# Two graph layers on one core: x scaled ahead of the residual sum, three edge tiles compared on ScalarE, weight splits reordered

### What is the reference?

```python
def _L0_gnn_ref(x, edge_index, W, b, diffusion_weights):
    h = x @ W + b
    row, col = (edge_index[0], edge_index[1])
    adj = adj.at[row, col].set(1.0)
    adj = adj.at[col, row].set(1.0)
    adj = adj + jnp.eye(N, dtype=h.dtype)
    row_sum = adj.sum(axis=1, keepdims=True)
    adj = adj / jnp.maximum(row_sum, 1.0)
    out = diffusion_weights[0] * h
    cur = h
    for i in range(STEPS):            # 3
        cur = adj @ cur
        out = out + diffusion_weights[i + 1] * cur
    return jax.nn.relu(out)

def _gcn_conv(x, W, b, src, dst, norm, n):
    msgs = x[src] * norm[:, None]
    agg = jax.ops.segment_sum(msgs, dst, num_segments=n)
    return agg @ W + b
...
    # second layer: edges plus self loops, norm = dinv[src] * dinv[dst]
    x = _gcn_conv(x_all, W1, b1, src, dst, norm, n)      # 512 -> 2048
    z = jax.nn.relu(x)
    z = _gcn_conv(z, W2, b2, src, dst, norm, n)          # 2048 -> 512
    zk = z.reshape(n, K, DELTA)                          # 8 groups of 64
    nrm = jnp.sqrt(jnp.sum(zk * zk, axis=2, keepdims=True))
    zk = zk / jnp.maximum(nrm, 1e-12)
...
    h = jnp.maximum(_layernorm(x, axis=-1), 0.0)
    x = x + _L0_gnn_ref(h, edge_index, L0_gnn_W, L0_gnn_b, L0_gnn_diffusion_weights)
    h = jnp.maximum(_layernorm(x, axis=-1), 0.0)
    x = x + _L1_gnn_ref(h, 10, 0, edge_index, 0, L1_gnn_W1, L1_gnn_b1, L1_gnn_W2, L1_gnn_b2)
```

### What does the change do?

VectorE compares 31 tiles (two groups of one tile first) and ScalarE three: (column - edge) squared, then relu(1 - that). The product of count tiles takes these in after tiles 6, 11 and 25. ScalarE multiplies x by the row sum ahead of the last node copy; VectorE takes max(bank, 0) and adds the scaled x, the second norm's epsilon is scaled to match, and GpSimd multiplies by the reciprocal ahead of the output. ScalarE's copies of weight chunks move: of unit 2 two stay ahead of the second norm and two go behind the feature copies, those of units 3 and later follow in the hidden loop, two per tile. Half of the output is normalized in two wide passes instead of eight narrow ones, and three stores are issued from SyncE, one from ScalarE.

The diff, with declarations of names left out:

```diff
@@ -62,8 +62,15 @@
     PER = D // P
     assert ET % 2 == 0 and NT == 2
 
-    GROUPS = [2] * 2 + [4] * ((ET - 10) // 4) + [2] * ((ET - 4 - (ET - 10) // 4 * 4) // 2)
-    assert sum(GROUPS) == ET
+    ACT_AFTER = [6, 11, 25]
+    AT = len(ACT_AFTER)
+    VT = ET - AT
+    GROUPS = [1, 1, 2] + [4] * ((VT - 7) // 4) + [2, 1]
+    assert sum(GROUPS) == VT
+
+    def place(q):
+        return q + sum(a < q for a in ACT_AFTER)
+
     ONEHOTS = 16
     HALF = D // 2
     ZR = 3
...
@@ -156,19 +165,22 @@
             z_sb[:, 0, k * NT * NG:(k + 1) * NT * NG].rearrange("p (h t g) -> p h t g", h=2, t=NT) for k in range(6))
         tiny = sb("tiny", [P, 1])
         floor_scale = sb("floor_scale", [P, NT])
+        act_square = bias2[:].bitcast(BF16).rearrange("p (k s n) -> p k s n", s=2, n=N)
+        act_onehots = [temp[:, 0, :].bitcast(BF16).rearrange("p (k s n) -> p k s n", s=2, n=N),
+                       root_bc[:].bitcast(BF16).rearrange("p (k s n) -> p k s n", s=2, n=N)]
         deg_root = sb("deg_root", [P, NT])
         ps = [ctx.enter_context(nc.psum_tensor(f"bank{i}", [P, 512], F32)) for i in range(8)]
 
 
         ps_count = [ps[0], ps[1]]
         ps_h0t = [ps[2], ps[3]]
-        ps_bias1 = ps[6][:, 0:HT]
+        ps_bias1 = ps[4][:, N:N + HT]
         ps_q = [ps[4], ps[5]]
         ps_tr = [ps[6], ps[7]]
         ps_srs = [ps[2], ps[3]]
         ps_b = [ps[6], ps[7]]
         ps_deg = ps[3][:, 0:N]
-        ps_root = ps[2][:, 0:N]
+        ps_root = ps[4][:, 0:N]
         ps_bq = [ps[0], ps[1]]
 
         ps_agg = [ps[2], ps[3], ps[6], ps[7]]
...
@@ -286,9 +298,12 @@
                 if u == RAW - 1:
                     sp.dma_start(bias1_rows[:], b1.rearrange("(j p) -> j p", p=P)).then_inc(bias1_in, 16)
                     sp.dma_start(bias2[:], b2.partition_broadcast(P)).then_inc(bias2_in, 16)
-            for k, t, parts in ((1, 0, NG // 2), (0, 0, ADDS)):
-                sp.wait_ge(part_done[k][t], parts)
-                sp.dma_start(out_rows[t][:, halves[k]], work[:, t, halves[k]]).then_inc(stored, 16)
+            sp.wait_ge(part_done[0][0], ADDS)
+            sp.dma_start(out_rows[0][:, halves[0]], work[:, 0, halves[0]]).then_inc(stored, 16)
+            sp.wait_ge(part_done[1][0], ADDS)
+            sp.dma_start(out_rows[0][:, halves[1]], work[:, 0, halves[1]]).then_inc(stored, 16)
+            sp.wait_ge(part_done[0][1], ADDS)
+            sp.dma_start(out_rows[1][:, halves[0]], work[:, 1, halves[0]]).then_inc(stored, 16)
             sp.wait_ge(stored, 16 * NT * len(halves))
 
         @block.gpsimd
...
@@ -316,7 +331,7 @@
                                         wt_hi[:, slot[u], c, :].bitcast(F32), ALU.subtract).then_inc(lo_done[u], 1)
 
             pool.wait_ge(counted, ET)
-            pool.wait_ge(poly_lo_done, NT)
+            pool.wait_ge(r_wt_done, 1)
             for c in range(DT):
                 split_lo(1, c)
...
@@ -342,7 +357,12 @@
                 for c in range(DT):
                     split_lo(u, c)
 
+            pool.wait_ge(x1_positive_done, NT)
+            for t in range(NT):
+                nc.gpsimd.tensor_scalar(x_sb[:, t, :], x_sb[:, t, :], r_inv[:, t:t + 1], None,
+                                        ALU.mult).then_inc(x1_done, 1)
             at = halves[0]
+            pool.wait_ge(x1_done, NT)
             pool.wait_ge(scaled_done, NG // 2)
             nc.gpsimd.tensor_tensor(work[:, 0, at], temp[:, 0, at], x_sb[:, 0, at],
                                     ALU.add).then_inc(part_done[0][0], ADDS)
...
@@ -361,6 +381,21 @@
 
             act.wait_ge(ones_done, 1)
             nc.scalar.activation(ready[:], ones_r[:, 0:1].bitcast(F32), ACT.Abs_reciprocal_sqrt).then_inc(table_ready, 1)
+            act.wait_ge(edges_in, 32)
+            nc.scalar.activation(minus_edge[:], edge_i[:, :, VT:ET], ACT.Copy, scale=-1.0).then_inc(minus_edge_done, 1)
+
+            def act_onehot(first, end, part):
+                act.wait_ge(minus_edge_done, 1)
+                act.wait_ge(column_done, 1)
+                for k in range(first, end):
+                    for s in range(2):
+                        nc.scalar.activation(act_square[:, k - first, s, :], column[:], ACT.Square,
+                                             bias=minus_edge[:, s, k:k + 1]).then_inc(act_square_done, 1)
+                act.wait_ge(act_square_done, 2 * end)
+                nc.scalar.activation(part, act_square[:, 0:end - first], ACT.Relu, bias=1.0,
+                                     scale=-1.0).then_inc(act_onehot_done, end - first)
+
+            act_onehot(0, 2, act_onehots[0])
             for t in range(NT):
                 act.wait_ge(x_in[t], 16)
                 nc.scalar.activation(work[:, t, :], x_sb[:, t, :], ACT.Copy,
...
@@ -379,13 +414,15 @@
             nc.scalar.activation(var_eps[:], square_total[:], ACT.Identity, bias=eps[:],
                                  scale=1.0 / D).then_inc(var_done, 1)
             for t in range(NT):
+                if t == 0:
+                    act_onehot(2, AT, act_onehots[1])
                 act.wait_ge(h0t_ps_done, t + 1)
                 nc.scalar.activation(h0t[:, :, t * P:(t + 1) * P], ps_h0t[t][:].rearrange("p (c n) -> p c n", n=P),
                                      ACT.Copy).then_inc(h0t_done, 1)
+            act.wait_ge(counted, ET)
+            nc.scalar.activation(count_b[:, 0, :], ps_count[0][:, 0:N], ACT.Copy).then_inc(count_done[0], 1)
             for c in range(DT - 1):
                 split_hi(1, c)
-            act.wait_ge(counted, ET)
-            nc.scalar.activation(count_b[:, 0, :], ps_count[0][:, 0:N], ACT.Copy).then_inc(count_done[0], 1)
 
             def q_hi(t):
                 act.wait_ge(rstd_done, 1)
...
@@ -427,48 +464,47 @@
             act.wait_ge(bq_written, 1)
             for t in range(NT):
                 nc.scalar.activation(ps_bq[t][:], bias0, ACT.Copy, scale=r_wt[:, t:t + 1]).then_inc(bq_seeded, 1)
+            act.wait_ge(s_done, NT)
+            for t in range(NT):
+                nc.scalar.activation(x_sb[:, t, :], x_sb[:, t, :], ACT.Copy,
+                                     scale=row_sum[:, t:t + 1]).then_inc(x_scaled, 1)
             q_hi(1)
+            act.wait_ge(deg_root_done, 1)
+            for t in range(NT):
+                nc.scalar.activation(root_eye[:, t, :], ident, ACT.Copy,
+                                     scale=deg_root[:, t:t + 1]).then_inc(root_eye_done, 1)
             for c in range(2):
                 split_hi(2, c)
-            act.wait_ge(deg_root_done, 1)
-            for t in range(NT):
-                nc.scalar.activation(root_eye[:, t, :], ident, ACT.Copy,
-                                     scale=deg_root[:, t:t + 1]).then_inc(root_eye_done, 1)
-            for c in range(2, DT):
-                split_hi(2, c)
-
-            for t in range(NT):
-                act.wait_ge(bq_ps_done, t + 1)
-                nc.scalar.activation(ps_bq[t][:], ps_bq[t][:], ACT.Relu,
-                                     scale=r_inv[:, t:t + 1]).then_inc(relu_done, 1)
-            act.wait_ge(root_ps_done, 1)
-            nc.scalar.activation(root_bc[:], ps_root, ACT.Copy).then_inc(root_bc_done, 1)
-            act.wait_ge(bias1_ps_done, 1)
-            nc.scalar.activation(bias1[:], ps_bias1, ACT.Copy).then_inc(bias1_done, 1)
+
             for t in range(NT):
                 act.wait_ge(minus_mean2_done, t + 1)
                 nc.scalar.activation(temp[:, t, :], x_sb[:, t, :], ACT.Square, bias=minus_mean2[:, t:t + 1],
                                      accum_out=square_total2[:, t:t + 1]).then_inc(x1_squared, 1)
-            for t in range(NT):
+
+            def h1_hi(t):
                 act.wait_ge(scale2_done, t + 1)
                 act.wait_ge(x1_positive_done, t + 1)
                 nc.scalar.activation(node_hi[:, t, :], ps_bq[t][:], ACT.Copy,
                                      scale=scale2[:, t:t + 1]).then_inc(h1_hi_done, 1)
+
+            h1_hi(0)
+            act.wait_ge(root_ps_done, 1)
+            nc.scalar.activation(root_bc[:], ps_root, ACT.Copy).then_inc(root_bc_done, 1)
+            h1_hi(1)
+            act.wait_ge(bias1_ps_done, 1)
+            nc.scalar.activation(bias1[:], ps_bias1, ACT.Copy).then_inc(bias1_done, 1)
             act.wait_ge(q_lo_done, NT)
             act.wait_ge(root_bc_done, 1)
             act.wait_ge(bias1_done, 1)
             for j in range(2):
                 nc.scalar.activation(ps_z[j][:, 0:N], root_bc[:], ACT.Copy,
                                      scale=bias1[:, j:j + 1]).then_inc(z_first_seeded, 1)
-            for c in range(2):
-                split_hi(3, c)
-            for c in range(2, DT):
-                split_hi(3, c)
             for c in range(DT):
                 act.wait_ge(agg_ps_done, c + 1)
                 nc.scalar.activation(feat_hi[:, c, :], ps_agg[c][:, 0:N], ACT.Copy).then_inc(agg_hi_done, 1)
-            for c in range(DT):
-                split_hi(4, c)
```

(125 more changed lines are left out.)

### Where does the old version spend its time?

One profiled execution on the slowest core, in us unless ns is written; L12 is line 12 of the kernel. 1 busy time (PEld: TensorE's weight loads), 2 busy tenths in 40 slices (PEclk: granted clock), 3 DMA queues, 4 the chain that ended last, 5 costly groups with the idle time before them and its releaser, 6 DMA issues.

```text
span 90.7 us, 1564 instructions
## 1 busy us (share of the span) xinstructions
PE 79.3 (88%) x542; PEld 67.5 (74%) x542; DVE 47.3 (52%) x117; ACT 50.5 (56%) x116; POOL 48.0 (53%) x50
## 2 busy tenths in 40 slices
PE   5989999999999592999999999999999999999000
PEld 3657985465578381999999999999999999998000
DVE  5799975899275970764431344313442111116990
ACT  2389745869399889995653366520154101145570
POOL 6000690299564599999999999999300000000030
PEclk9999999999999999999999999999999999999955
DMA  1789902997079802938365000000000000000015
GB/s 20 125 335 403 382 23 42 346 395 268 0 192 399 329 12 46 379 57 321 129 246 217 0 0 7 0 0 0 0 0 7 0 0 0 0 0 0 0 45 187
DMA packets 6374, 11.14 MB, mean 123 GB/s; under 512 B 720, under 2 KB 1248, under 8 KB 6368
## 3 DMA queue, kind: packets, MB, share of 16 engines
q1 hardware_dynamic: 5792, 10.77, 33.9%
q10 hardware_dynamic: 576, 0.28, 1.1%
HBM read 10.53 MB, written 0.52 MB: 122 GB/s over the span
## 4 chain that ended last, share of the span: by engine, by line
PE 70%; ACT 11%; DVE 11%; DMA 2%; issue 2%; DVEq 0%; ACTq 0%
PE bank L761 58%; PE bank L792 5%; DVE raw L551 5%; ACT wt_hi L359 5%; PE bank L841 3%; DMA edge_i<-in_dst 2%; PE bank L958 2%; DVE work L744 2%; DVE bank L644 2%; ACT bank L442 1%; PE bank L807 1%; ACT bank L461 1%; ACT temp L450 1%; DVE z_sb L703 1%; ACT node_hi L393 1%
## 5 line engine op out<-in xcount | busy, mean ns | idle before, releaser
L315 POOL TENSOR_TENSOR wt_lo<-raw,wt_hi 128x512 fp32r<-128x512 f32 x32 | 40.2, 1290 | 5.6 <-DVE poly_lo L581 4.1
L690 DVE SCALAR_TENSOR_TENSOR z_lo<-bank,z_hi 128x256 fp32r<-128x256 f32 x16 | 6.8, 424 | 27.0 <-ACT z_hi L478 26.9
L478 ACT ACTIVATE z_hi<-bank 128x256 fp32r<-128x256 f32 x16 | 6.1, 384 | 23.3 <-PE bank L761 23.2
L359 ACT ACTIVATE wt_hi<-raw 128x512 fp32r<-128x512 f32 x32 | 18.1, 625 | 1.3 <-DMA raw<-in_L_gnn_W 1.3
L761 PE MATMUL bank<-feat_hi,wt_hi 128*128 128x256 f32 x64 | 16.1, 284 | 1.7 <-ACT feat_hi L469 1.7
L761 PE MATMUL bank<-feat_hi,wt_lo 128*128 128x256 f32 x64 | 16.0, 283 | 0.0
L761 PE MATMUL bank<-wt_hi,z_lo 128*128 128x256 f32 (+1 forms) x48 | 15.4, 320 | 0.0
L761 PE MATMUL bank<-wt_hi,z_hi 128*128 128x256 f32 (+1 forms) x48 | 15.3, 319 | 0.0
L761 PE MATMUL bank<-wt_lo,z_hi 128*128 128x256 f32 (+1 forms) x48 | 15.2, 317 | 0.0
L761 PEld LDWEIGHTS bank<-feat_hi,wt_hi 128*128 128x128 f32 x64 | 12.2, 191 | 1.9 <-issue 1.9
L347 POOL TENSOR_TENSOR work<-temp,x_sb 128x256 f32<-128x256 f32 x1 | 0.7, 725 | 22.7 <-ACT temp L511 22.7
(11 more groups left out here) (125 smaller groups left out, 111.1 us busy)
## 6 DMA issues: line engine op xcount, KB each, us to landing
raw<-in_L_gnn_W SPq DMA_DIRECT2D x9, 1024.0 KB, 5.8
x_sb<-in_x SPq DMA_DIRECT2D x2, 256.0 KB, 3.9
z_sb<-in_L_gnn_b SPq DMA_DIRECT2D x1, 256.0 KB, 5.2
bias<-in_L_gnn_b SPq DMA_DIRECT2D x1, 256.0 KB, 7.2
out<-work SPq DMA_DIRECT2D x2, 128.0 KB, 1.7
out<-work ACTq DMA_DIRECT2D x2, 128.0 KB, 1.9
edge_i<-in_src SPq DMA_DIRECT2D x1, 17.0 KB, 1.6
edge_i<-in_dst ACTq DMA_DIRECT2D x1, 17.0 KB, 2.0
```

What stands on the lines that cost most here:

```text
L315: nc.gpsimd.tensor_tensor(wt_lo[:, slot[u], c, :], raw[:, u % RAW, c, :], wt_hi[:, slot[u], c, :].bitcast(F32), ALU.subtract).then_inc(lo_ ...
L359: nc.scalar.activation(wt_hi[:, slot[u], c, :], raw[:, u % RAW, c, :], ACT.Copy).then_inc(hi_done[u], 1)
L478: nc.scalar.activation(z_hi[:, j % ZR, :], ps_z[j % ZR][:, 0:N], ACT.Relu).then_inc(z_hi_done, 1)
L690: nc.vector.scalar_tensor_tensor(out=z_lo[:, j % ZR, :], in0=ps_z[j % ZR][:, 0:N], scalar=0.0, in1=z_hi[:, j % ZR, :].bitcast(F32), op0=AL ...
```

### How long did it take before?

| what | value |
|---|---|
| median of 3 runs | 92.86 us (92.66 to 94.12) |
| the profiled execution's own time | 92.64 us |
| its span | 90.7 us |
| PE busy | 79.3 us (88%) |
| DVE busy | 47.3 us (52%) |
| ACT busy | 50.5 us (56%) |
| POOL busy | 48.0 us (53%) |

### What did the forecast say?

TensorE's stream of 336 matmuls, 45.78 us from 36.12 us, stays unchanged, so its start and the ends decide. Sum: 92.86 - 3.1 (middle) - 0.3 (start) + 0.2 (GpSimd) = 89.7 us, range 88.5 to 91.0.

### What happened to the run time?

Change in run time: -2.5%.

The changed kernel took 90.44 us (median of 4 runs, 90.43 to 90.44) against 92.87 (92.66 to 94.12): a ratio of 0.9746, 95% interval 0.9727 to 0.9765, 2.4 us less. The kernel before has a slower state in some of its executions (94.12 us here), and the ratios compare without those. The span of the profiled execution fell from 90.7 to 88.2 us.

The account below looks back on a forecast made before the run.

Parts of the forecast that it names:

- its largest term: Middle, ahead of TensorE's hidden stream: 1.7 us from the rectifier and 1.4 us from the weight copies, together 3.1 us gained.
- the hand-over of the rectifier to VectorE: Middle: VectorE takes the bank straight from TensorE, its first sum near 26.6 instead of 28.3 us; about 1.7 us gained.
- the order of weight copies behind it: Ahead of the first feature copy: four weight chunks on ScalarE, from 33.60 to 35.71 us, go behind it; about 1.4 us gained.
- The count: Start: VectorE's 9.91 us for 34 tiles drop by 0.9 us, of which little arrives; 0.3 us gained.
- the late third tile: Start: ScalarE's third tile comes near 12.3 us, and TensorE waits for it with five tiles left.
- GpSimd's low parts: Unit 3: GpSimd needs six chunks, from near 33.5 to about 41 us, so TensorE waits some 0.2 us.
- The forecast's way to a slower kernel: Hidden stream: TensorE waits some 1.5 us at each of three weight units; with the late third tile 95 us; slower 0.02.
- The end: Output: two wide passes for eight narrow ones, against three stores in a row on one queue; no change in time.

### Why the prediction of 89.7 us came near, and where its steps failed

The kernel went from 92.87 to 90.44 us. The forecast was 89.7 us, range 88.5 to 91.0, faster by over 2% with a chance of 0.87: the time lies in the range and the direction is right. The size was 0.7 us too hopeful, and a good part of its largest term was credited to the wrong part of the change.

**The main cause.** ScalarE's copies of weight chunks that nobody needed yet stood in program order ahead of work on the chain. With this order alone changed in the kernel before, the time fell from 92.87 to 90.29 us (90.05 to 90.47), as much as the whole change brings. With the old order put back into the changed kernel the time rose by 1.48 us to 91.92. In the kernel before, two chunks of unit 2 (0.57 us each) kept the rectifiers until 27.70 us, though the first bank was ready at about 26.5, and four chunks of unit 3 (2.11 us) kept the first feature copy until 35.71, though the aggregation had ended by 34.37. After the change TensorE's stream of hidden matmuls began at 32.84 instead of 36.12 us.

**The middle of the kernel: the sum was right, the credit was not.** The prediction gave 1.7 us to the hand-over of the rectifier to VectorE (with x scaled in advance) and 1.4 us to the order of weight copies behind it, 3.1 in all. The stretch from the first polynomial product to the first hidden matmul gave 3.37. Four kernels split it (us):

| kernel | this stretch | less than before |
|---|---|---|
| before | 18.87 | |
| everything changed but the order of weight copies | 17.34 | 1.53 |
| only the order of weight copies changed | 16.15 | 2.72 |
| changed | 15.50 | 3.37 |

The two parts overlap: 1.53 + 2.72 is 0.88 more than 3.37. About 1.0 us of the gap from 26.5 to 28.3 us was the wait of the rectifiers behind two weight chunks, and either part removes it, the hand-over because VectorE takes the bank itself (its first sum began at 26.63 us with the old order too), the order because ScalarE is free in time. So with the rectifiers alone put back on ScalarE the kernel took 91.06 us, only 0.62 more than the changed kernel, and VectorE's first sum began at 27.26 us instead of 26.64: one pass of ScalarE. The step that failed is the reading of the whole gap as the price of the rectifier on ScalarE, which made the order look like the smaller part. Taken in the prediction's own sequence, the hand-over first, the 1.7 us measured 1.53 and the 1.4 us measured 1.84. The second was too small because the prediction counted from the end of the whole aggregation (34.37 us), while the first feature copy needs only the first bank: in the changed kernel it starts at 32.31 us, with the last four matmuls of the aggregation running from 31.99 to 32.63. By the same 0.32 us behind the start of its last four matmuls (33.57) the kernel before could have started it near 33.9, an estimate that makes the wait 1.8 us.

**The count: 0.3 us of gain forecast, 0.09 of loss in the trace.** The prediction saw the late third tile coming (near 12.3 us; it was there at 12.54) and VectorE's compares fell from 9.91 to 9.11 us, nearly by the 0.9 said. But TensorE waited 0.66 us for that tile. With all three tiles back on VectorE the polynomial began at 17.01 us instead of 17.34, so the three tiles cost 0.33 us. That the loss against the kernel before is only 0.09 is due to two other edits, which the prediction did not count and no run separates: the filler matmuls went behind the count and ScalarE's copy of the count ahead of its weight chunks, and with these, and no tile on ScalarE, the polynomial began 0.24 us earlier than before (17.01 against 17.25). With two tiles on ScalarE and the third on VectorE it began at 16.64 us, and the kernel took 89.74 us against 90.04 with none on ScalarE, on the same chip. So the idea is worth some 0.2 to 0.3 us in the form with two tiles, part of which may be the arrival of the edges, and costs about 0.3 with three.

**GpSimd's low parts: 0.2 us forecast, 0.37 measured.** The mechanism is the one forecast. GpSimd started its third chunk of unit 2 at 34.12 us instead of 31.66 and needed 7.59 us for six chunks, so unit 3 was whole at 41.70, while TensorE had run out of work near 41.4. The forecast was 33.5 for the start and 41 for the end. The timeline of TensorE's weight loads shows this one stop:

```profile
41.74 0.19 PEld L796 LDWEIGHTS bank<-feat_hi,wt_hi 128*128 128x128 f32 x1 [0.32 <-POOL wt_lo L330]
```

With the old order put back the stream was again 45.78 us long, as in the kernel before; with the new one 46.15. The forecast's way to a slower kernel, a stop at each of three weight units, did not come: from 41.75 us on, the 270 matmuls ran through.

**The end: nothing forecast, 0.41 us lost.** From the last matmul to the end of the span it took 7.28 us instead of 6.87. The prediction set two wide passes against eight narrow ones and three stores on one queue against two, and called it even. The queue is not the cause: with the last store moved to ScalarE's queue the issues were over 0.49 us earlier and the kernel took 90.43 us, the same. The kernel before with only the order of weight copies changed keeps the old ending, and there it took 6.8 us again, though its last issue was over later (5.02 us behind the last matmul) than in the run with the moved store (4.85), which ended at 7.3. What goes with the later end is the first store: it leaves 3.96 us behind the last matmul instead of 3.40, and from its issue to the end of the span every one of these kernels needs 3.3 to 3.5 us, of which the four transfers take some 1.6 to 1.8 with the DMA engines full in between (share 1.01 and 1.05, 332 and 342 GB/s in two windows of the changed kernel; 1.02 and 332 GB/s in one of the kernel before). Eight narrow passes had released a quarter of the output half-way. No run has the narrow passes back in the changed kernel, so this is read from the endings of four traces. From the end of the last issue, at 86.26 us, to the end of the span it took 1.9 us. The Trainium skill, "DMA: Bandwidth & Descriptors", section "Latency and other measured facts", puts the fixed cost of a DMA at about 2 us. That agrees with the 1.9, and with 1.8 in the kernel before; in the run with the moved store it was 2.4 us, so there it was not this cost behind the last issue that set the end.

The terms by the traces: 3.37 - 0.09 - 0.37 - 0.41 = 2.5 us of span, against the forecast of 3.1 + 0.3 - 0.2 + 0 = 3.2. The middle gave 0.27 more than forecast; the count, GpSimd's wait and the end took 0.39, 0.17 and 0.41 more, so that the total came near partly because misses of both signs met.

### What carries over to other kernels?

A gap ahead of an operation belongs first to whatever stood in front of it in the engine's program order, and only then to the operation: before you credit a gain to moving work to another engine, ask what the gap would be if the first engine were merely free in time. Two parts of a change can remove the same wait, so measure each alone and each taken back; here the two ways gave 2.72 and 1.84 us for the order. Work for later (weight copies here) goes behind the next step of the chain, as long as its consumer still gets it; work out by the consumer's rate when that will be; here this gave the wait to within 0.2 us. Work given to a second engine helps only if its last piece comes before the first engine would have made it, and at the end of a kernel look at when the first store leaves, and not only at the last.

### What did the runs show of the hardware that was not expected?

Two small operations of VectorE (TENSOR_SCALAR on 128x2 values) took 1.19 and 1.06 us while GpSimd worked on weight chunks, and 0.22 and 0.18 us when GpSimd stood still. Not every small operation is held so: a reciprocal of 128x2 values beside GpSimd took 0.15. Of the kernel before (timeline):

```profile
20.25 1.19 DVE L613 TENSOR_SCALAR r_wt<-row_sum,dw_total 128x2 f32<-128x2 f32 x1
...
25.82 0.15 DVE L626 RECIPROCAL inv_deg<-deg 128x2 f32<-128x2 f32 x1
25.90 1.06 DVE L629 TENSOR_SCALAR deg_mean<-deg 128x2 f32<-128x2 f32 x1
```

Of the changed kernel, where both stand in gaps of GpSimd (it works from 18.01 to 23.02 and from 26.31 us):

```profile
17.65 0.22 DVE L625 TENSOR_SCALAR r_wt<-row_sum,dw_total 128x2 f32<-128x2 f32 x1
...
23.29 0.18 DVE L661 TENSOR_SCALAR deg_mean<-deg 128x2 f32<-128x2 f32 x1
```

The two long ones end within 0.1 us of the end of a GpSimd instruction (GpSimd's three chunks end at 21.42 us, the first of two at about 26.9). The Trainium skill, "GPSIMD Engine Reference", section "Key points", says that GpSimd shares its SBUF interfaces with VectorE and that they contend when VectorE is in a mode that uses two ports or has two SBUF inputs. The four durations agree with such a contention; in which mode VectorE ran is in no trace. GpSimd's own power of 128x2 values may show it from the other side: 3.62 us beside VectorE's compares before, 1.45 us after, when it ran from 11.22 us and the compares ended at 12.1. None of these stood on the chain.

The count follows the arrival of the edges where VectorE leads it: in the kernel with the order alone changed, the four times spread over 0.42 us (90.05 to 90.47), while the changed kernel, in which ScalarE's two tiles and its x work lead the chain from 3 to 12 us, stayed within 0.01 us (90.43 to 90.44). The traces agree: with three tiles on ScalarE the compares began anywhere from 2.84 to 3.00 us and the first polynomial product at 17.33 or 17.34 in all four kernels, while with all tiles on VectorE in the old form it began at 16.96 and 17.25 us when the compares began at 2.86 and 3.08.
